# An attention and mixture-of-experts layer on one core: padded v-sum products, fewer rank products, and a top-2 choice from the eight-largest instruction

### What does this kernel compute?

```python
def mala_attn(q, k, v):              # after rotary embedding of q and k; per head, 16 wide
    kv = jnp.einsum('bshd,bshe->bhde', k, v)
    num = jnp.einsum('bshd,bhde->bshe', q, kv) * scale + v.sum(axis=1)[:, None, :, :]
    den = jnp.einsum('bshd,bhd->bsh', q, k.sum(axis=1)) * scale + seq_len
    return num / den[..., None]

o = (mala_attn(q, k, v) + lepe_conv(v, lepe_w, lepe_b)) * (hidden_states @ Wg.T)
x = x + o @ Wo.T                     # x: 16 batches x 512 tokens x 128

gate_probs = jax.nn.softmax(layernorm(x) @ gate_w.T, axis=-1)    # 8 experts
top_v, top_i = jax.lax.top_k(gate_probs, 2)
for e in range(E):                   # 128 -> 512 -> 128 per expert
    h = jax.nn.silu(layernorm(x) @ w1[e] + b1[e])
    out = out + (h @ w2[e] + b2[e]) * comb_w[..., e:e + 1]
x = x + out
```

### What does the change do?

The operands of the two v-sum products are padded from 33 to 128 (columns of one product, rows of the other). The ranks of a batch take 5 products in place of 14. The two one-hot rows of the choice come from the eight-largest and index-of-the-largest instructions on the logits, four of each per batch, and one comparison, in place of twice five operations on the probabilities and one to take the first choice out. The choice for the last two batches is worked in three pieces of the second stage, and the table follows sooner. The weights of experts 6 and 7 are split in steps 3 and 4, one in each.

```diff
-TAILS_AT, TAILS_IN, TABLE_AT = 5, 3, N_EARLY - 1
+TAILS_AT, TAILS_IN, TABLE_AT = 4, 3, N_EARLY - 1
...
+        def halved_in(i):
+
+            return [e for e in range(E) if (e // 2 if e < E - 2 else e - E // 2 + 1) == i]
...
             for e in range(2, E):
                 load_expert(e)
-            load_x(4)
+                if e == E - 3:
+                    load_x(4)
...
-        v_end = sa("v_end", [VR, H])
-        ends = sa("ends", [VR, P])
-        ends_r = sa("ends_r", [VR, P], F32R)
-        vrow = sa("vrow", [VR, ND], F32R)
+        v_end = sa("v_end", [P, H])
+        ends = sa("ends", [P, P])
+        ends_r = sa("ends_r", [P, P], F32R)
+        vrow = sa("vrow", [P, ND], F32R)
...
                 at = routed(f).start
-                for j in range(SUB):
-                    dst = ranks_of(f)[:, j * E:(j + 1) * E]
-                    last = nc.tensor.matmul(dst, bef16[:], oh16[:, at + j, :], start=True, stop=(f == 0 and j == 0))
-                    for k in range(j):
-                        last = nc.tensor.matmul(dst, one16[:], oh16[:, at + k, :], start=False, stop=(f == 0 and k == j - 1))
-                    if f > 0:
-                        last = nc.tensor.matmul(dst, one16[:], cum16[:, f - 1, :], start=False, stop=True)
+                dst = ranks_of(f).rearrange("p (j e) -> p j e", j=SUB)
+                nc.tensor.matmul(dst, bef16[:], oh16[:, at:at + SUB, :], start=True, stop=True)
+                if f > 0:
+                    nc.tensor.matmul(dst, one16[:], cum16[:, f - 1:f, :].to_broadcast([P, SUB, E]), start=False, stop=True,
+                                     skip_group_check=True)
+                for k in range(SUB - 1):
+                    last = nc.tensor.matmul(dst[:, k + 1:SUB], one16[:], oh16[:, at + k:at + k + 1, :].to_broadcast([P, SUB - 1 - k, E]),
+                                            start=False, stop=True, skip_group_check=True)
                 last.then_inc(s["rank_psum"], 1)
...
-                    nc.tensor.matmul(kvp[0:VR, 0:D], xsum[o][:].to_broadcast([P, VR]), wproj[:, 4, :], start=True, stop=True).then_inc(s["vs_psum"], 1)
+                    nc.tensor.matmul(kvp[:, 0:D], xsum[o][:].to_broadcast([P, P]), wproj[:, 4, :], start=True, stop=True).then_inc(s["vs_psum"], 1)
...
-                        nc.tensor.matmul(both, ends_r[:], vrow[:].unsqueeze(1).to_broadcast([VR, 2, ND]), start=True, stop=True)
+                        nc.tensor.matmul(both, ends_r[:], vrow[:].unsqueeze(1).to_broadcast([P, 2, ND]), start=True, stop=True)
...
-                if (t, c) == (3, 1):
+                if (t, c) == (1, 3):
...
-                if (t, c) == (5, 1):
+                if (t, c) == (3, 2):
...
-                if (t, c) == (6, 1):
+                if (t, c) == (4, 2):
...
-                    nc.scalar.copy(vrow[:, 0:D], kvp[0:VR, 0:D]).then_inc(s["v_row"], 1)
+                    nc.scalar.copy(vrow[:, 0:D], kvp[:, 0:D]).then_inc(s["v_row"], 1)
...
-            def shift_logits(b, i=NB, par=0, n=1):
+            def top_values(b, i=NB, par=0, n=1):
                 link, w = chain(b * RT_STEPS, i, par), slice(0, n * SUB)
                 after(dve, "lgs_ready", b + n)
-                link(nc.vector.tensor_reduce(red[:, w], lgs[:, w], AX_X, ALU.max), 5)
-                if i < NB:
-                    for k in range(6, 10):
-                        statistic(i, par, k)
+                for j in range(n * SUB):
+                    last = nc.vector.max(top8[:, j, :], lgs[:, j, :])
+                link(last, 5)
                 after(dve, "ex_ready", b)
-                nc.vector.tensor_tensor(lg[:, w], lgs[:, w], bc(red, n), ALU.subtract).then_inc(s["lg_sub"], n)
+                nc.vector.tensor_tensor(lg[:, w], lgs[:, w], top8[:, w, 0:1].to_broadcast([P, n * SUB, E]), ALU.subtract
+                                        ).then_inc(s["lg_sub"], n)
+                for j in range(n * SUB):
+                    last = nc.vector.max_index(top_at[:, j, :], top8[:, j, :], lgs[:, j, :])
+                link(last, 6)
+
+            def one_hots(link, at, n):
+                w, wide = slice(0, n * SUB), [P, TOP_K, n * SUB, E]
+                link(nc.vector.tensor_tensor(oh[:, :, w], expert_no.unsqueeze(1).unsqueeze(1).to_broadcast(wide),
+                                             top_at[:, w, 0:TOP_K].rearrange("p j k -> p k j").unsqueeze(3).to_broadcast(wide),
+                                             ALU.is_equal), at)
 
             def normalise(b, link, i, par, n):
                 w = slice(0, n * SUB)
                 after(dve, "ex_ready", b + n)
-                link(nc.vector.tensor_reduce(red[:, w], ex[:, w], AX_X, ALU.add), 10)
-                link(nc.vector.reciprocal(red[:, w], red[:, w]), 11)
+                link(nc.vector.tensor_reduce(red[:, w], ex[:, w], AX_X, ALU.add), 13)
+                link(nc.vector.reciprocal(red[:, w], red[:, w]), 14)
                 low_tokens(i, 1 - par)
-                link(nc.vector.tensor_tensor(pr[:, w], ex[:, w], bc(red, n), ALU.mult), 12)
-
-            def best(link, src, hot, at, n):
-                w = slice(0, n * SUB)
-                link(nc.vector.tensor_reduce(red[:, w], src, AX_X, ALU.max), at)
-                link(nc.vector.tensor_tensor(hot, src, bc(red, n), ALU.is_equal), at + 1)
-
-            def lowest(link, hot, at, n):
-                w = slice(0, n * SUB)
-                link(nc.vector.tensor_tensor(by_batch(tmp8[:, w], n), by_batch(hot, n), each(rankw, n), ALU.mult), at)
-                link(nc.vector.tensor_reduce(red[:, w], tmp8[:, w], AX_X, ALU.max), at + 1)
-                link(nc.vector.tensor_tensor(hot, tmp8[:, w], bc(red, n), ALU.is_equal), at + 2)
-
-            def others(link, at, n):
-                w = slice(0, n * SUB)
-                link(nc.vector.scalar_tensor_tensor(pr2[:, w], oh[:, 0, w], -2.0, pr[:, w], ALU.mult, ALU.add), at)
+                link(nc.vector.tensor_tensor(pr[:, w], ex[:, w], bc(red, n), ALU.mult), 15)
 
             def keep(b, link, i, par, at, n):
                 w = slice(0, n * SUB)
@@ -1098,19 +1097,21 @@
 
             def choose(b, i, par):
 
-                shift_logits(b, i, par)
-                link = chain(b * RT_STEPS + 1, i, par)
+                top_values(b, i, par)
+                if i < NB:
+                    for k in range(7, 12):
+                        statistic(i, par, k)
+                link = chain(b * RT_STEPS + 2, i, par)
+                one_hots(link, 12, 1)
                 normalise(b, link, i, par, 1)
-                best(link, pr[:, 0:SUB], oh[:, 0, 0:SUB], 13, 1)
-                lowest(link, oh[:, 0, 0:SUB], 15, 1)
-                others(link, 18, 1)
-                best(link, pr2[:, 0:SUB], oh[:, 1, 0:SUB], 19, 1)
-                lowest(link, oh[:, 1, 0:SUB], 21, 1)
-                keep(b, link, i, par, 24, 1)
+                keep(b, link, i, par, 16, 1)
+                if i < NB:
+                    for k in range(3, 5):
+                        early_piece(i, k)
 
             def place(b, n=1):
 
-                link, w = chain(b * RT_STEPS + 17 + n), slice(0, n * SUB)
+                link, w = chain(b * RT_STEPS + 8 + n), slice(0, n * SUB)
                 after(dve, "rank_psum", b + n)
                 ranks = ranks_of(b) if n == 1 else XB[:, 0:n * SUB * E]
                 nc.vector.tensor_tensor(by_batch(rk[:, w], n), ranks.rearrange("p (n j e) -> p n j e", n=n, j=SUB), each(reg0, n),
@@ -1174,7 +1175,7 @@
                     nc.vector.tensor_scalar(kvbd[:, D:ND], hmask[:, D:ND], KV[:, D:D + 1], None,
                                             ALU.mult).then_inc(s["ks_masked"], 1)
                     after(dve, "v_row", c + 1)
-                    low = slice(VR - 1, VR)
+                    low = slice(LOW_ROW, LOW_ROW + 1)
                     nc.vector.tensor_tensor(vrow[low, 0:D], kvp[low, 0:D], vrow[low, 0:D].bitcast(F32),
                                             ALU.subtract).then_inc(s["v_low"], 1)
                     early_read(i)
@@ -1244,9 +1245,8 @@
                     low_tokens(i, o)
                     if has_ln(i) and not hurry:
                         variances(i, par)
-                if 0 <= i < E // 2:
-                    split_low(2 * i)
-                    split_low(2 * i + 1)
+                for e in halved_in(i):
+                    split_low(e)
 
             tb = [0]
 
@@ -1377,32 +1377,23 @@
             def drain(t, c):
                 two = slice(0, 2 * SUB)
                 if (t, c) == (0, 2):
-                    shift_logits(PAIR, n=2)
+                    top_values(PAIR, n=2)
                 if (t, c) == (0, 3):
-                    link = chain(PAIR * RT_STEPS + 1)
-                    normalise(PAIR, link, NB, 0, 2)
-                    best(link, pr[:, two], oh[:, 0, two], 0, 2)
+                    one_hots(chain(PAIR * RT_STEPS + 2), 0, 2)
+                    normalise(PAIR, chain(PAIR * RT_STEPS + 3), NB, 0, 2)
```

(55 more changed lines are left out.)

### Where does the old version spend its time?

How to read it: one execution, slowest core, us unless ns; L and a number is a source line. 1 busy time by engine, 2 the same in 40 slices (tenths; PEclk the granted TensorE clock), 3 DMA queues, 4 the chain that set the end, 5 groups by cost and what they waited for, 6 DMA issues and landing times. The chain is left out here.

```text
span 542.6 us, 10233 instructions
## 1 busy us (share of the span) xinstructions
PE 498.3 (92%) x2821; PEld 400.5 (74%) x2821; DVE 446.5 (82%) x1400; ACT 304.2 (56%) x671; POOL 350.1 (65%) x322
## 2 busy tenths in 40 slices
PE   1999989999999999995889999999999999999993
PEld 1877777777777787774667767888888887777872
DVE  6778878888889888885677777888888899888985
ACT  2544444433334334423577876777777777767772
POOL 3433258888888888788620740288887887777773
PEclk9999979999999999998599999999999999999997
DMA  8723996885888961117435897789999999999965
GB/s 272 244 95 113 360 328 233 305 305 204 305 302 304 328 230 44 37 38 257 134 119 197 299 329 273 248 282 290 294 296 289 299 315 312 325 334 323 315 202 154
DMA packets 63817, 134.77 MB, mean 248 GB/s; under 512 B 8208, under 2 KB 22928, under 8 KB 58768
## 3 DMA queue, kind: packets, MB, share of 16 engines
q1 hardware_dynamic: 51984, 116.79, 60.4%
q0 software_dynamic: 11776, 17.32, 12.6%
HBM read 29.83 MB, written 63.09 MB: 171 GB/s over the span
## 5 line engine op out<-in xcount | busy, mean ns | idle before, releaser
L895 POOL DMA_INDIRECT rows_in<-yrow,slots x128 | 125.6, 981 | 58.8 <-issue 34.6
L1452 DVE TENSOR_TENSOR hl<-hf,hh 128x512 fp32r<-128x512 f32 x156 | 109.6, 703 | 8.4 <-ACT hh L858 3.5
L854 ACT ACTIVATE hf<-qp,wst 128x512 f32<-128x512 f32 x104 | 72.1, 693 | 36.1 <-PE qp L496 32.2
L1450 DVE CAST hh<-hf 128x512 fp32r<-128x512 f32 x144 | 66.2, 460 | 20.4 <-ACT hf L854 19.8
L944 POOL DMA_INDIRECT yrow<-rows_out,slots x40 | 41.7, 1044 | 39.9 <-DMA rows_out<-yo 28.4
L754 ACT ACTIVATE yrow<-xres,nb,rs 128x128 f32<-128x128 f32 x64 | 26.4, 482 | 58.0 <-DVE nb L1131 58.0
L960 POOL DMA_INDIRECT xres<-rows_out,slots x32 | 50.1, 1565 | 9.7 <-issue 8.2
L854 ACT ACTIVATE hf<-kvp,wst 128x512 f32<-128x512 f32 x52 | 36.0, 692 | 22.7 <-PE kvp L496 21.4
L494 PE MATMUL qp<-xT_h,wst 128*128 128x512 f32 x104 | 45.7, 440 | 1.9 <-DVE xT_l L1410 1.8
L903 POOL TENSOR_TENSOR rs<-ve,half 128x8 f32<-128x8 f32 x20 | 33.8, 1690 | 19.5 <-DVE ve L1014 19.0
L840 ACT ACTIVATE yo<-gate_wo,wv 128x128 f32<-128x128 f32 x156 | 44.2, 372 | 1.1 <-PE gate_wo L489 1.1
(11 more groups left out here) (224 smaller groups left out, 1409.0 us busy)
## 6 DMA issues: line engine op xcount, KB each, us to landing
wst<-wres SPq DMA_DIRECT2D x39, 1030.5 KB, 5.0
rows_out<-tail SPq DMA_DIRECT2D x28, 1280.0 KB
xg<-rows_in SPq DMA_DIRECT2D x39, 272.0 KB, 3.5
rows_out<-yo SPq DMA_DIRECT2D x39, 256.0 KB, 3.1
wraw<-in_w_experts SPq DMA_DIRECT2D x8, 512.0 KB, 4.2
out_x<-xres SPq DMA_DIRECT2D x16, 256.0 KB, 4.1
rows_in<-tail SPq DMA_DIRECT2D x11, 272.0 KB, 3.5
rows_in<-yrow,slots POOLq DMA_INDIRECT x128, 4.7
```

What stands on the lines that cost most here:

```text
L854: nc.scalar.activation(hf[n % N_H][:], hbank(t, c), ACT.Silu, bias=b_part(wst[t % NBUF], c, 1)).then_inc(s["h_silu"], 1)
L895: nc.gpsimd.indirect_dma_start(rows_in, bass.IndirectOffsetOnAxis(ap=slots[:, f, k, j:j + 1], axis=0), rows_of(f)[:, j, :], None).then_inc ...
L1450: nc.vector.tensor_copy(hh[n % N_H][:], hf[n % N_H][:]).then_inc(s["h_high"], 1)
L1452: nc.vector.tensor_tensor(hl[n % N_H][:], hf[n % N_H][:], hh[n % N_H][:].bitcast(F32), ALU.subtract).then_inc(s["h_low"], 1)
```

### How long did it take before?

| what | us |
|---|---|
| median of 3 runs | 543.92 (543.83 to 547.02) |
| span of the profiled execution | 542.6 |
| busy: PE, DVE, POOL, ACT | 498.3, 446.5, 350.1, 304.2 |
| first stage, up to about | 245 |
| DVE on one 128x32 operation of the choice | 0.18 to 0.20 |
| PE waiting for `q_s` before L620, 100 to 220 us | 4.5 in 9 waits |
| ScalarE's `ex` waiting for DVE's `lg`, once after 250 us | 4.3 |

### What was expected?

TensorE was taken to pace the first stage, with GpSimd limiting the saving in steps with scatters. The sum was 543.9 - 6.0 - 3.2 - 1.5 = 533; predicted 533.5 us, from 528 to 540.5.

### What happened to the run time?

New time over old: 0.9762, so faster.

The changed kernel takes 532.38 us (median of 4 runs, 530.92 to 533.01) against 545.47 for the kernel before beside it: a ratio of 0.9762, with a 95% interval of 0.973 to 0.9793, or 13.1 us less. The profiled execution has a span of 531.2 us against 542.6.

The account below looks back on a forecast made before the run.

Parts of the forecast that it names:

- twelve steps with scatters: First stage: GpSimd allows at most about 0.55 us less a step; 0.5 taken in each of twelve, 6.0 us.
- the four steps without them: First-stage steps without scatters: 0.8 us saved in each of four, 3.2 us.
- the change of stage: Between first and second stage: VectorE's choice loses twelve chained operations, gains sixteen short ones; 1.5 us less.
- the tiles: Second stage: the remaining tiles do not change.
- the moved splits: Steps without scatters: the moved weight halves cost or give nothing.
- a cost of changing shape: TensorE around the 33-row products: twice about 0.15 us after, once 0.2 before; padding removes some 0.5 a step.
- the 33-column product: TensorE, first stage: padding this product should give 0.2 us a step.
- Fewer rank products: TensorE, first stage: nine fewer rank products give 0.2 us a step.
- GpSimd's bound: First stage: busy time and issue gaps make 38.5 of 40 us; a scatter step falls by at most about 0.55.
- TensorE as the pace of all steps: First stage: TensorE sets the pace, busy 38.66 of 40 us; alone it could save about 1.3 us a step.
- the wait for `q_s`: First stage: the shorter VectorE choice brings `q_s` earlier, so its wait, 0.5 us a step, mostly goes.

### Why the total was right and its parts were not

**The total.** The forecast was 10.7 us less, from 543.9: 6.0 from twelve steps with scatters, 3.2 from the four steps without them, 1.5 from the change of stage, nothing from the tiles (which leaves 533.2, stated as 533.5). Measured were 532.4 us against 545.5 side by side, 2.4% faster, and profiled spans 11.4 us apart. These 11.4 us are made up otherwise: 9.1 from the twelve steps with scatters, 3.6 from the start and the steps without them, nothing from the change of stage, and 1.1 lost in the tiles. That the total came out within 1.1 us is in part luck: the first stage gave 3.5 us more than forecast, nearly all of it in one step that the sum did not look at, and what lies behind it gave 2.7 less.

**The main cause.** The largest part, 5.2 us, comes from steps 4 and 5 (a step is the stretch between two copies of the gate's projection by ScalarE), and it comes from the shorter choice of two experts. In the kernel before, step 4 took 19.5 us where 14.6 was usual: the long chain of the choice and two weight splits of 2.4 us held VectorE back, TensorE waited 1.1 and 1.4 us, and then ran at 1.2 GHz instead of 2.4 for 6.8 us. With everything changed but the choice, its place in the second stage and the order of one load for which no engine waited, the kernel took 538.9 us, steps 4 and 5 took 33.2 us together and the clock fell twice; with everything changed but the place of the splits it took 534.1, the two steps took 29.3 and the clock stayed up in them; changed in full, 28.9. In the three kernels with the old choice the clock fell in step 4 or 5, in the five with the new one it did not, each of the eight seen in one profile.

**The clock.** The page "TensorE: Matmul & The Clock Gate", Part 1, of the Trainium skill names the same two levels and ties them to how busy the engine has been. This case's traces agree as to the order of things: waits first, then 1.27 us for four products that take 0.73. But a wait of this size does not settle it: in the kernel before with only the splits moved, TensorE waited 1.44 us in step 4 without a fall and 1.47 us in step 5 with one, and in the changed kernel it waited 1.76 us in step 5 and kept 2.4 GHz. What tips it is not shown; what is shown is that the falls went with the long choice. This term was missing from the sum, which took the moved splits as worth nothing and looked only at middle steps. Taken alone, the moved splits indeed gave nothing measurable (545.2 against 545.6 us).

**Padding: right in kind, too small in size.** The prediction read a cost of changing shape from the spacing of the two 33-row products and put it at 0.5 us a step, and the 33-column product at 0.2. With the padding alone taken back the kernel took 536.6 us, and steps 1 to 3 took 39.4 us instead of 36.6, 0.93 us a step. The start and the three steps behind it, all without scatters, brought 3.6 us together where 3.2 were forecast. The rows of a middle step show where the missing 0.2 lay. Around the 33-row products the starts moved together by 0.48 us (0.66 to 0.37 us ahead of the second, 0.29 to 0.21 and 0.32 to 0.21 behind the two), around the 33-column product by 0.20, as forecast. But the ordinary products behind them also hand over sooner, by 0.11 us each time (0.92 to 0.81 for the eight behind the 33-column product, 0.57 to 0.46 for the four behind the second 33-row one), and that was not in the sum; in all these starts give 0.90 us. The page "TensorEngine Tiling (Array Packing)", Key Properties, states in the Trainium skill that changing the tiling mode drains TensorE; the spacing agrees with that, though no run separates the change from the number of rows itself.

**Fewer rank products.** They were put at 0.2 us a step of TensorE. By the rows of a middle step the product behind them now starts 0.14 us after the first of them (145.97 to 146.11 us) where it was 0.37 (157.56 to 157.93). They exist only in the steps that GpSimd holds; no run had them alone.

**GpSimd's bound: right, and reached.** The prediction said that GpSimd lets a step with scatters fall by at most 0.55 us, and took 0.5 in each of twelve. The middle step, 6 to 13, fell by 0.45, from 14.65 to 14.19 us. That it is GpSimd that holds it there is shown: cutting its sum of two tiles from 1.31 to 0.75 us (half of the keys left out) shortened the step by 0.57, while giving TensorE the 0.9 us of the unpadded products back (14.18 us) or taking 0.65 us off VectorE's subtraction (14.20 us) changed nothing. What failed is the same 0.5 for all twelve: step 4 gave 5.5 us, and the other eleven 3.5 and not 5.5, since step 5 lost 0.4 (it now has a split) and steps 14 and 15 saved 0.3 together.

**TensorE as the pace of all steps: only for the steps without scatters.** In the scatter steps it was busy 38.7 of 40 us before, but either relief moved the step near GpSimd's limit: the new choice without padding reached 14.18 us, padding with the old choice 14.45, both with the fewer rank products. That the wait for `q_s`, VectorE's half of the rotated q, would mostly go was wrong: it grew from 4.5 to 8.3 us in 120. TensorE now waits for what waits for GpSimd's `rs`, the factors of the normalisation.

**The change of stage: 1.5 us forecast, nothing came.** From step 15 to the first tile's end it took 39.5 us both times. TensorE's longest waits there, 2.6 us now and 3.6 before, were for normalised rows, which wait for GpSimd's `rs`, and it was at the lower clock for 20.5 us instead of 17.1. In the four other profiles with the new choice, all with 17.1 us at the lower clock, this stretch took 38.2 to 38.6 us, about 1 us less than the kernel before with the same 17.1. So some gain is there, and the longer low clock took it back in this profile; which of them falls longer was not settled. The first eight tiles, with the choice of the last two batches spread over fewer of them, took 59.2 us against 59.1.

**The tiles.** The second stage lost 1.1 us in the profiles compared here. The code of the last 30 tiles is the same, and over all eight profiles they took 193.2 to 198.4 us, so nothing is read from that.

### What carries over to other kernels?

Look at every step of a pipeline, not only at a middle one: a one-time backlog on a helper engine (here 2.4 us of weight splitting behind a long chain) can make TensorE wait twice and then run at half its clock. The long step cost about 5 us over its neighbours, more than the eleven steps behind it gave together. Add up each engine's busy time and its issue gaps to see which one the next saving runs into, and check that by cutting one of its operations. And keep VectorE operations with two operands in SBUF away from the time of a GpSimd sum: here the step stayed at 14.2 us, since GpSimd holds it, but the whole took 529.4 us instead of 532.4.

### What did the runs show of the hardware?

A VectorE subtraction of 128x32 took 0.16 us by itself and up to 1.32 us while GpSimd added two tiles of 128x512 from SBUF, ending with it; four eight-largest instructions beside such a sum took the usual 0.36 us together, and statistics instructions went on beside it too. With the subtraction placed later, 0.6 us before the sum's end, it took 0.64 us and again ended with it. The page "SBUF — State Buffer" of the Trainium skill, "Who interferes with whom", says that such a VectorE instruction with two SBUF inputs contends with a GpSimd instruction that reads SBUF, and that the later one blocks; the trace agrees.

Padding made small products cheaper: three a step (two of 33 rows, one of 33 columns), padded to 128, cost 0.93 us less a step, part of it in the ordinary products behind them.

Halving the columns of GpSimd's sum took it from 1.31 to 0.75 us.

TensorE's clock fell to 1.2 GHz in the middle of a busy stretch, for 3.4 or 6.8 us in step 4 or 5, behind waits of 1.4 to 1.5 us, and stayed at 2.4 GHz behind others of 1.44 and 1.76 us.
